# A click-rate tower on eight cores: the second dense layer with the batch as its stationary side, and its last dot product on VectorE

### What is the reference?

```python
e = jnp.stack([tbl_0[ids[:, 0]], ..., tbl_38[ids[:, 38]]], axis=1)   # (1024, 39, 16)
x0 = h = e
outs = []
for W in (W0, W1):                                  # (128, 39*39) and (128, 39*128)
    Wr = W[:, :, 0].reshape(128, 39, h.shape[1])
    h = jnp.einsum('bfd,bqd,hfq->bhd', x0, h, Wr)
    outs.append(h)
z = jnp.sum(jnp.concatenate(outs, axis=1), axis=2)  # (1024, 256)
h = jnp.concatenate([z, dense_ctx], axis=1)         # (1024, 272)
h = jnp.maximum(h @ W_top1 + b_top1, 0.0)           # (1024, 512)
h = jnp.maximum(h @ W_top2 + b_top2, 0.0)           # (1024, 256)
y = h @ W_top3                                      # (1024, 1)
```

### What was edited?

- The second dense layer is computed with the relu'd first layer `m1` as stationary side, and its 256 columns of weights as moving side: four matmuls of 256 columns into one bank, with samples on partitions, for eight of 128 columns.
- Its bias, which was added by the evictions, is a matmul of its own in `tower_dense`: the dense features with their row of ones, against a table that is zero but for the bias in the row that meets the ones.
- Relu, the product with `W_top3` (now copied to all 128 partitions) and the sum over the 256 neurons are one VectorE instruction with `accum_out`, into column 0 of `y` (128x32, cleared by GpSimd at the start). The last layer's matmuls and the evictions of ScalarE go.
- VectorE transposes `y` in blocks of 32x32, which leaves the results on four partitions, and the store writes four rows of 32 results.
- The weights `wt` grow from 2052 to 2304 columns, `dense` from 640 to 896.

```diff
         w1 = sb("w1", [P, NF, H])
-        wt = sb("wt", [P, W_T1 + W_T2 + K2 + K2])
+        wt = sb("wt", [P, W_T1 + W_T2 + M2])
         wt1 = wt[:, 0:W_T1].rearrange("p (k n) -> p k n", k=2)
         wt2 = wt[:, W_T1:W_T1 + W_T2].rearrange("p (k n) -> p k n", k=K1)
-        wt3 = wt[:, W_T1 + W_T2:W_T1 + W_T2 + K2]
-        bt2 = wt[:, W_T1 + W_T2 + K2:W_T1 + W_T2 + 2 * K2]
-        dense = sb("dense", [ND + 1, M1 + NB])
...
+        wt3 = wt[:, W_T1 + W_T2:W_T1 + W_T2 + M2]
...
+        dense = sb("dense", [ND + 1, M1 + NB + M2])
         wdense = dense[:, 0:M1]
         dense_t = dense[:, M1:M1 + NB]
+        bias2 = dense[:, M1 + NB:M1 + NB + M2]
...
-        m2 = sb("m2", [P, K2, NB])
-        y = sb("y", [1, NB])
+        m2 = sb("m2", [NB, M2])
...
+        y = sb("y", [NB, 32])
+        y_t = sb("y_t", [NB, 32])
...
-        b_z, b_m1, b_m2, b_y = b_l1[NPH % 2], b_arr + [b_x], b_g, b_l1[(NPH - 1) % 2]
+        b_z, b_m1, b_m2 = b_l1[NPH % 2], b_arr + [b_x], b_l1[(NPH - 1) % 2]
...
-        s_m2c = sem("m2_second_half_ready")
-        s_m2v = sem("m2_first_half_ready")
-        s_m3 = sem("mlp3_done")
+        s_y0 = sem("y_cleared")
+        s_ysum = sem("y_summed")
...
             sp.wait_ge(s_y, 1)
-            sp.dma_start(out.rearrange("n o -> o n"), y[:, :]).then_inc(s_out, 16)
+            sp.dma_start(out.rearrange("(k n) o -> k (n o)", n=32), y_t[0:NB:32, :]).then_inc(s_out, 16)
             sp.wait_ge(s_out, 16)
...
         def _(pool):
+            pool.memset(y[:, :], 0.0).then_inc(s_y0, 1)
             pool.memset(es[:, :, :], 0.0).then_inc(s_es0, 1)
...
             dve.wait_ge(s_m2, 1)
-            dve.tensor_scalar(m2[:, 0, :], b_m2[0][:, 0:NB], bt2[:, 0:1], 0.0, ALU.add, ALU.max).then_inc(s_m2v, 1)
+            dve.wait_ge(s_y0, 1)
+            dve.scalar_tensor_tensor(m2[:, :], b_m2[:, 0:M2], 0.0, wt3, ALU.max, ALU.mult, accum_out=y[:, 0:1]).then_inc(s_ysum, 1)
+            dve.wait_ge(s_ysum, 1)
+            dve.transpose(y_t[:, :], y[:, :]).then_inc(s_y, 1)
...
@@ -460,10 +467,6 @@
             for k in range(K1):
                 act.wait_ge(s_m1, k + 1)
                 act.activation(m1[:, k, :], b_m1[k][:, 0:NB], ACT.Relu).then_inc(s_m1c, 1)
-            act.wait_ge(s_m2, 2)
-            act.activation(m2[:, 1, :], b_m2[1][:, 0:NB], ACT.Relu, bias=bt2[:, 1:2]).then_inc(s_m2c, 1)
-            act.wait_ge(s_m3, 1)
-            act.activation(y[:, :], b_y[0:1, 0:NB], ACT.Copy).then_inc(s_y, 1)
...
                 pe.wait_ge(s_xd, NPH)
+                pe.wait_ge(s_htc, NPH)
                 for k in range(K1):
                     pe.matmul(b_m1[k][:, 0:NB], wdense[:, k * P:(k + 1) * P], dense_t, start=True, stop=False)
+                pe.matmul(b_m2[:, 0:M2], dense_t, bias2, start=True, stop=False)
...
@@ -589,14 +594,8 @@
                     pe.matmul(b_m1[k][:, 0:NB], wt1[:, 1, k * P:(k + 1) * P], z2[:, :], start=False, stop=True).then_inc(s_m1, 1)
                 for i in range(K1):
                     pe.wait_ge(s_m1c, i + 1)
-                    for k in range(K2):
-                        m = pe.matmul(b_m2[k][:, 0:NB], wt2[:, i, k * P:(k + 1) * P], m1[:, i, :], start=(i == 0), stop=(i == K1 - 1))
-                        if i == K1 - 1:
-                            m.then_inc(s_m2, 1)
-                for i in range(K2):
-                    pe.wait_ge(s_m2v if i == 0 else s_m2c, 1)
-                    m = pe.matmul(b_y[0:1, 0:NB], wt3[:, i:i + 1], m2[:, i, :], start=(i == 0), stop=(i == K2 - 1))
-                m.then_inc(s_m3, 1)
+                    m = pe.matmul(b_m2[:, 0:M2], m1[:, i, :], wt2[:, i, :], start=False, stop=(i == K1 - 1))
+                m.then_inc(s_m2, 1)
...
-    wt = _np.concatenate([by_partition(a["W_top1"][0:2 * P]), by_partition(a["W_top2"]), by_partition(a["W_top3"]),
-                          a["b_top2"].reshape(-1, P).T], axis=1)
+    wt = _np.concatenate([by_partition(a["W_top1"][0:2 * P]), by_partition(a["W_top2"]), _np.repeat(a["W_top3"].T, P, axis=0)], axis=1)
     wt1_dense = _np.concatenate([a["W_top1"][2 * P:], a["b_top1"][None]], axis=0)
+    bias2 = _np.zeros((ND + 1, M2), f32)
+    bias2[ND] = a["b_top2"]
...
-            "wt": _np.ascontiguousarray(wt), "wdense": _np.ascontiguousarray(_np.concatenate([wt1_dense, dense], axis=1)),
...
```

More of the change, by code:

```diff
@@ L89, in build @@
     NHI = max(highs)
-    K1, K2 = M1 // P, M2 // P
+    K1 = M1 // P
     BANKS = 3
@@ L108, in build @@
     assert all(x is not None for b, r in zip(pairs, rows) for x in b[:r // NF])
-    assert K1 == BANKS + 1 and K2 == 2 and GROUP * D == P and NB == P and COLS <= 448 and GMAX * P <= 512 and GMAX * HALF_N <= 512
+    assert K1 == BANKS + 1 and M2 <= 512 and GROUP * D == P and NB == P and COLS <= 448 and GMAX * P <= 512 and GMAX * HALF_N <= 512
     assert NSB == 5 and NBC == 4 and BIG <= 32 and SMALL <= 32 and KG <= P and D == 16
@@ L731 @@
             "small": _np.ascontiguousarray(small), "sels": sels, "w0": w0_pairs.reshape(KR, 2, NPROD * H), "w1": w1,
-            "wt": _np.ascontiguousarray(wt), "wdense": _np.ascontiguousarray(_np.concatenate([wt1_dense, dense], axis=1)),
+            "wt": _np.ascontiguousarray(wt), "wdense": _np.ascontiguousarray(_np.concatenate([wt1_dense, dense, bias2], axis=1)),
         })
```

### What does the profiler show before the change?

The page is one execution under the profiler, slowest core; times in us unless marked ns, Lnnn a source line. Parts: engine busy times, 40 slices in busy tenths (PEclk is TensorE's granted clock), DMA queues, the critical chain, the costliest instruction groups (busy, mean ns, idle before and its releaser), DMA issues.

```text
span 83.6 us, 1552 instructions; the slowest of 8 cores (81.9 to 83.6 us)
## 1 busy us (share of the span) xinstructions
PE 75.9 (91%) x597; PEld 67.1 (80%) x597; DVE 36.3 (43%) x84; ACT 30.4 (36%) x60; POOL 39.5 (47%) x58
## 2 busy tenths in 40 slices
PE   4999997079998999999999999999999799999980
PEld 1365992079677999999899989999997699999950
DVE  1583279584409808912880495079216120000010
ACT  3200060326325046742792476367415720001420
POOL 3498999899988998899899200000000000000000
PEclk9999999965579999999999999999999999999999
DMA  0789985182173128210399400000000000000000
GB/s 13 117 162 261 258 174 110 9 275 24 4 223 100 8 20 292 24 12 3 78 305 365 107 15 0 0 0 4 0 0 8 0 0 0 0 0 0 8 0 0
DMA packets 2313, 6.22 MB, mean 74 GB/s; under 512 B 1003, under 2 KB 1148, under 8 KB 2178
## 3 DMA queue, kind: packets, MB, share of 16 engines
q1 hardware_dynamic: 1446, 5.87, 24.9%
q0 software_dynamic: 832, 0.24, 4.1%
q10 hardware_dynamic: 28, 0.01, 0.0%
HBM read 6.09 MB, written 0.00 MB: 73 GB/s over the span
## 4 chain that ended last, share of the span: by engine, by line
PE 72%; DMA 9%; POOL 7%; ACT 3%; issue 3%; DVE 2%; DVEq 0%
PE b_l L553 31%; PE b_l L583 11%; PE b_g L566 7%; DMA xg<-in_table,idx 7%; POOL xg L294 6%; PE b_arr L538 5%; PE b_arr L472 3%; PE b_x L530 2%; DMA misc<-in_misc 2%; PE b_x L529 2%; PE b_g L503 2%; PE b_g L593 2%; PE b_l L503 1%; ACT g_sb L437 1%; PE b_x L544 1%
## 5 line engine op out<-in xcount | busy, mean ns | idle before, releaser
L294 POOL DMA_INDIRECT xg<-in_table,idx x26 | 32.2, 1239 | 6.4 <-issue 4.5
L553 PE MATMUL b_l<-w,prod 117*128 117x128 f32 (+1 forms) x224 | 30.8, 281 | 0.3 <-DVE prod L368 0.3
L553 PEld LDWEIGHTS b_l<-w,prod 117*128 117x128 f32 (+1 forms) x224 | 27.6, 191 | 1.5 <-issue 1.2
L368 DVE TENSOR_TENSOR prod<-arr,b_arr 117x384 f32<-117x384 f32 (+3 forms) x42 | 19.6, 504 | 20.8 <-ACT arr L425 18.2
L437 ACT ACTIVATE g_sb<-b_g 128x480 f32<-128x480 f32 (+1 forms) x11 | 9.8, 985 | 3.9 <-PE b_g L566 3.9
L425 ACT ACTIVATE arr<-b_arr 117x384 f32<-117x384 f32 (+1 forms) x18 | 7.8, 454 | 8.2 <-PE b_arr L538 7.5
L538 PE MATMUL b_arr<-x_parts,sels 128*117 128x384 f32 (+1 forms) x30 | 9.7, 385 | 0.0
L583 PE MATMUL b_l<-g_sb,w 128*128 128x128 f32 x78 | 9.0, 276 | 0.0
L583 PEld LDWEIGHTS b_l<-g_sb,w 128*128 128x128 f32 x78 | 8.8, 192 | 0.1
L472 PE MATMUL b_x<-warm 128*128 128x512 bf16 x12 | 5.5, 630 | 1.2 <-DVE warm L300 1.2
L566 PE MATMUL b_g<-xd,h_t 64*128 64x160 f32 x64 | 6.0, 315 | 0.6 <-ACT h_t L432 0.4
(11 more groups left out here) (78 smaller groups left out, 71.9 us busy)
## 6 DMA issues: line engine op xcount, KB each, us to landing
w<-in_w SPq DMA_DIRECT2D x3, 640.0 KB
wt<-in_wt SPq DMA_DIRECT2D x1, 1026.0 KB
w_raw<-in_w SPq DMA_DIRECT2D x1, 819.0 KB
w<-in_w SPq DMA_DIRECT2D x1, 576.0 KB
small<-in_small SPq DMA_DIRECT2D x1, 544.0 KB, 7.9
small<-in_small SPq DMA_DIRECT2D x1, 480.0 KB, 6.0
xg<-in_table,idx POOLq DMA_INDIRECT x26, 4.5
sels_raw<-in_sels SPq DMA_DIRECT2D x1, 298.2 KB, 8.4
```

The source lines that it names most:

```text
L294: pool.indirect_dma_start(xg[:, j, :], None, table, bass.IndirectOffsetOnAxis(ap=idx[0:KG, j:j + 1], axis=0)).then_inc(s_gather[p], 16)
L368: dve.tensor_tensor(prod[0:K, at % PROD_RING, 0:N], arr[p % 2][i][0:K, 0:N], b_arr[(ARRS * p + j) % BANKS][0:K, 0:N], ALU.mult).then_inc(s ...
L553: m = pe.matmul(b_l1[p % 2][:, g * H:(g + 1) * H], prod[0:K, at % PROD_RING, g * P:(g + 1) * P], w0[0:K, n * H:(n + 1) * H], start=(n == 0 ...
```

### How fast was the old version?

| what | value |
| --- | --- |
| time, median of 3 runs | 85.48 us (85.23 to 85.81) |
| profiled execution, its own time | 85.47 us |
| span of its slowest core (core 7) | 83.6 us |
| spans of the eight cores | 81.9 to 83.6 us |
| mean granted TensorE clock, every core | 0.958 or 0.959 of full speed |
| TensorE matmuls busy | 75.9 us, 91% |
| VectorE busy | 36.3 us, 43% |
| ScalarE busy | 30.4 us, 36% |
| GpSimd busy | 39.5 us, 47% |
| issue of the final store, SyncE | 81.66 us |

### Faster or slower?

Change in run time: +1.7%.

The change made the kernel slower: 86.78 us (median of 6 runs, 86.39 to 87.26) against 85.31 us of the kernel before beside it (85.07 to 85.81). The ratio is 1.0168, with a 95% interval of 1.0121 to 1.0215. The forecast was 85.5 us, with 86.1 as its upper end.

A forecast was written before the change was run, and what follows sets the result against it. TensorE was taken to bound the kernel's end without a gap; +0.45 us for the bias matmul and -0.44 for the shorter end sum to about zero, giving 85.5 us, range 84.9 to 86.1.

The forecast's parts named there:

- The added matmul's own time: End of `tower_dense`, ahead of the tower: the second layer's bias matmul of 256 columns delays all behind it, +0.45 us.
- The shorter end: Second layer to store: one VectorE pass and a transpose replace 1.32 us of steps; with a later start 0.88, 0.44 less.
- The sum: Whole kernel: +0.45 us for the added matmul and -0.44 for the end, about zero.
- The way to the slower side that was named: End of the kernel: slow store, slow accumulating pass and exposed weight load, 0.3 us each, would give 86.4 us.
- a slow store: Final store: four short rows of 128 bytes land later than one of 512, 0.3 us; the forecast itself took them as equal.
- a slow drain of the accumulating pass: VectorE's pass of 256 columns after the second layer: it drains slowly, costing 0.3 us.
- an exposed first weight load of the second layer: Start of the second layer on TensorE: its first stationary load is exposed, costing 0.3 us.

### Why was the prediction wrong?

**The main cause.** TensorE's clock falls to half, 1.2 of 2.4 GHz, for about 3.4 us at the start of the tower, in some of the cores, and one such core is enough, as the slowest sets the time. In each of the six runs of the changed kernel at least one core ended at 84.6 us or later, with a mean clock of 0.94; in 23 runs of the kernel before none ended later than 84.4. The fall comes with the bias matmul that the change put at the end of `tower_dense`, 17 rows by 256 columns. A matmul of that shape, added alone to the kernel before, gave 87.23 us, a ratio of 1.0161, and late falls in five of eight profiled cores. With the changed kernel's dense and bias matmuls spread over 128 rows, zeros in the new ones and the same columns, the time was 85.45 us against 85.60 for the kernel before, and no profiled core fell late.

**Which cores are caught.** All seven late falls, in these two kernels, began 44.4 us after the end of the core's early fall, and where the early fall ended differs from core to core. A core was caught when that moment lay between 0.1 us ahead of the tower's first matmul and 0.7 us behind it. In the kernel before it lay 0.06 to 0.58 us behind in all eight profiled cores, in the kernel with 128 rows it lay in that range in three, and none of these fell. So the clock falls there only with the added matmul of few rows, and where a core's early fall ended decides whether it is caught. That place varied from core to core, so how many cores are caught is chance.

**What a fall costs.** In the profiled execution of the changed kernel the 39 matmuls of the tower took 10.60 us in a core whose clock fell, and 9.0 in one whose clock stayed up: 1.6 us. The two cores with a late fall ended at 84.9 and 84.7 us, the other six at 79.8 to 83.6. With the 0.44 and -0.49 us of the next two steps a fall makes 1.6 us, and the time grew by 1.47 us, from 85.31 to 86.78.

**The added matmul's own time: right.** The prediction put 0.45 us for 256 columns, fully on the path, since TensorE and not the last copy sets the start of the tower. From the last matmuls of the first interaction layer to the tower it went from 1.55 to 1.99 us, +0.44.

**The shorter end: right in the records.** The prediction took 0.44 us off, by one VectorE pass and one transpose in the place of a relu, two matmuls and a copy. From the start of the second layer to the issue of the store it went from 3.12 to 2.63 us, -0.49. The pass took 0.42 us with 0.08 more to read the sum, and the transpose 0.21. With the bias matmul left out altogether, and so the bias, the kernel took 85.47 us, no less than the kernel before (ratio 1.0005, 0.9967 to 1.0042), so that this gain was not seen in that time; its records, from the first interaction layer's last matmuls to the store, were 0.48 us shorter. Why is open. The one time that fits the gain is the comparison of the two kernels with late falls: the changed kernel, 86.78 us, is 0.45 us faster than the kernel before with the added matmul alone, 87.23 us. But their cores fell in different numbers, so this is no separate test.

**The sum: right only where the clock stays up.** It gave about zero, and three cores of the changed kernel began the last matmuls of the first interaction layer at 66.0 to 66.4 us and had no late fall; they ended at 83.2 to 83.6 us. The four cores of the kernel before that began them at 66.0 to 66.4 us ended at 83.2 to 83.6 us too.

**The step that failed.** The sum left the granted clock out. It took the added matmul for its duration only and the tower at the length that it has in the profile of the kernel before, where no core falls late; a fall of the clock was neither a term of the sum nor among its ways to the slower side. In its place the runs showed 1.6 us lost in the tower of each core that was caught. The place where the matmul was added was thin already: TensorE waits 0.4 us for `h1_t`, the copy of the first layer's last result, and then works for over a microsecond with 17 of 128 rows. The share of busy time there hides this, as it is 2.98 of 3.40 us in the kernel before and after alike; the shape in the record, 17x128, shows it.

**The way to the slower side that was named.** The prediction named a slow store, a slow drain of the accumulating pass and an exposed first weight load of the second layer, with 0.3 us each. None of them was it. From the issue of the store to the end of the span it was 1.94 us before and 2.04 after; the pass took 0.42 us and 0.08; and the second layer's first matmul started 0.22 or 0.23 us behind the one before it in both kernels.

**Another place for the bias.** Behind the tower's 39 matmuls, the same 17-row matmul let no profiled core fall late, and the time was 86.09 us (ratio 1.0036, 0.9990 to 1.0082). Two of its eight runs, without a trace, had one core at 86.3 and 86.6 us with a mean clock of 0.921, which is not explained. There it cost 0.71 us between matmuls of 128 rows, where it had cost 0.44 behind others of 17 rows.

**What stays open.** What the chip counts in such a stretch was not measured, only that with 128 rows the fall stayed away. With 128 rows a pause of 0.33 us without a weight load ahead of the tower went too, and no run has the one without the other. Nor is it known whether single cores of the kernel before have a late fall now and then: the eight profiled ones have none, and its other runs left no trace.

### What carries over to other kernels?

A matmul with few rows in a stretch that is already thin, after a wait and among others like it, can cost far more than its columns: here 0.44 us of work brought 3.4 us at half clock behind it, a loss of 1.6 us, in whichever cores were caught. Before work is added in such a place, read the shapes there and not only the busy share, and look at the granted clock of every core, as the metric takes the worst of eight. Filling the unused rows with zeros cost no time on TensorE here (0.94 and 0.60 us against 0.93 and 0.59) and kept the clock up.

### What did the runs show of the hardware that was not expected?

- The granted clock fell with TensorE at work. In the seven cores of the two kernels that had the late fall it fell between 0.1 us ahead of the tower's first matmul and 0.7 us behind it, stayed at half for about 3.4 us, though TensorE was busy with 128-row matmuls all the time, and then came back. The longest wait of TensorE in the 3.4 us ahead was of about 0.4 us.
- The Trainium skill (TensorE: Matmul & The Clock Gate, HAM oscillation — how this bites in real kernels) tells of a clock that falls when TensorE waits for transfers between bursts of matmuls. The early fall agrees as far as the idle time goes: in core 2 of the changed kernel TensorE is idle from 14 to 17 us for all but 0.2 us, though it waits there for a result of VectorE (2.81 us). The late fall came without such a wait, and the same waits, with the matmuls behind them over 128 rows, drew none in eight cores.
- A 17-row matmul among 128-row matmuls costs more than its columns: one of 256 columns cost 0.71 us between 128-row matmuls and 0.44 behind 17-row ones. Behind it no weight was loaded for 0.33 us; with the same matmuls over 128 rows the tower started 0.09 us earlier (1.90 us after the first interaction layer's last matmuls began, not 1.99).
- The early fall is not in every core either: core 1 of the changed kernel kept its full clock throughout and ended at 79.8 us, 3.4 us before core 0.
